# First projection turn of a half moved to the values' bank, and the beginning's row stacks dealt anew

**Trace summary.** The page is one execution under the profiler, slowest core; times in us unless marked ns, Lnnn a source line. Parts: engine busy times, 40 slices in busy tenths (PEclk is TensorE's granted clock), DMA queues, the critical chain, the costliest instruction groups (busy, mean ns, idle before and its releaser), DMA issues.

```text
span 737.7 us, 12339 instructions
## 1 busy us (share of the span) xinstructions
PE 665.9 (90%) x4445; PEld 157.8 (21%) x4445; DVE 660.5 (90%) x829; ACT 596.0 (81%) x1137; POOL 222.7 (30%) x370
## 2 busy tenths in 40 slices
PE   8888899999999999999899999999899998899931
PEld 2311122221111121222211221222211121122220
DVE  4689799999999999999999999999999999996387
ACT  5767688888888888898888888898888888889910
POOL 4941610311012415450142414450142113330513
PEclk9969999999999999999999999999999999999965
DMA  3163003333041103342061103342051100000401
GB/s 89 46 168 78 13 16 101 101 75 86 16 116 51 30 16 102 101 101 59 16 144 52 31 16 102 101 100 60 17 116 52 44 2 17 16 16 17 122 21 29
DMA packets 35720, 45.30 MB, mean 61 GB/s; under 512 B 7774, under 2 KB 17893, under 8 KB 35660
## 3 DMA queue, kind: packets, MB, share of 16 engines
q1 hardware_dynamic: 35084, 44.38, 22.6%
q10 hardware_dynamic: 576, 0.14, 0.1%
HBM read 21.77 MB, written 22.74 MB: 60 GB/s over the span
## 4 chain that ended last, share of the span: by engine, by line
PE 46%; DVE 43%; issue 5%; ACT 3%; POOL 3%; POOLq 0%; DVEq 0%; ACTq 0%
DVE neg_max L987 35%; PE psum L572 18%; PE psum L625 17%; PE psum L609 4%; ACT probs L940 2%; PE psum L641 2%; DVE stats L1033 1%; PE psum L661 1%; PE psum L681 1%; PE psum L689 1%; DVE amax L1056 1%; POOL res L1487 1%; PE psum L650 1%; DVE shift_turned L995 1%; DVE moments L1039 0%
## 5 line engine op out<-in xcount | busy, mean ns | idle before, releaser
L987 DVE TENSOR_REDUCE neg_max<-psum 128x1 f32<-128x1024 f32 x488 | 577.4, 1216 | 31.0 <-PE psum L572 26.1
L940 ACT ACTIVATE probs<-psum 128x512 f32<-128x512 f32 x1024 | 533.6, 607 | 84.4 <-PE psum L609 84.0
L609 PE MATMUL psum<-q_stack,k_stack 53*128 53x512 bf16 x1024 | 332.4, 388 | 2.1
L572 PE MATMUL psum<-k_stack,q_stack 51*128 51x512 bf16 x976 | 292.5, 386 | 34.5 <-DVE neg_max L987 21.0
L625 PE MATMUL psum<-probs,v_stage 128*32 128x512 f32 x2048 | 274.9, 609 | 1.0 <-ACT probs L940 0.8
L572 PEld LDWEIGHTS psum<-k_stack,q_stack 51*128 51x128 bf16 x976 | 56.5, 95 | 348.7 <-DVE neg_max L987 279.5
L1342 POOL TENSOR_TENSOR shift_parts<-neg_max,zeros 128x16 bf16<-128x16 f32 x31 | 6.8, 220 | 346.3 <-DVE neg_max L987 346.0
L609 PEld LDWEIGHTS psum<-q_stack,k_stack 53*128 53x128 bf16 x1024 | 71.6, 94 | 84.3 <-ACT probs L940 78.9
L625 PEld LDWEIGHTS psum<-probs,v_stage 128*32 128x32 f32 x2048 | 40.5, 108 | 71.6 <-issue 55.6
L1370 POOL TENSOR_TENSOR v_stage<-v_full,bias_all 128x32 f32<-128x32 f32 x128 | 27.3, 254 | 0.0
L853 ACT ACTIVATE rest<-psum 128x1024 bf16<-128x1024 bf16 (+2 forms) x6 | 4.5, 743 | 25.2 <-PE psum L672 25.2
(11 more groups left out here) (123 smaller groups left out, 364.1 us busy)
## 6 DMA issues: line engine op xcount, KB each, us to landing
head_outputs<-heads_sb SPq DMA_DIRECT2D x32, 256.0 KB, 2.0
q_stack<-query_rows SPq DMA_DIRECT2D x30, 192.0 KB, 3.9
k_stack<-key_rows_scratch SPq DMA_DIRECT2D x30, 192.0 KB, 5.5
query_rows<-q_parts SPq DMA_DIRECT2D x18, 256.0 KB
key_rows_scratch<-k_parts SPq DMA_DIRECT2D x18, 256.0 KB
x_res<-in_x SPq DMA_DIRECT2D x4, 512.0 KB, 6.9
xT<-in_xt SPq DMA_DIRECT2D x3, 512.0 KB, 5.1
numer<-head_outputs SPq DMA_DIRECT2D x3, 512.0 KB, 4.8
```

The lines of the kernel that those rows point to most:

```text
L572: mm = nc.tensor.matmul(max_slot(k)[:, kh, :], q_stack[rows, slot, head // 2, q0:q0 + 128], k_stack[rows, slot, head // 2, kh * 512:(kh + ...
L609: nc.tensor.matmul(ring(b, h, "exp", 2 * k + n), k_stack[rows, slot, head // 2, kt * 128:(kt + 1) * 128], q_stack[rows, slot, head // 2, q ...
L940: nc.scalar.activation(probs[:, k, n, :], ring(b, h, "exp", 2 * k + n), ACT.Exp)\
L987: nc.vector.tensor_reduce(neg_max[:, h % 2, column:column + 1], max_slot(k), op=ALU.max, axis=AX.XY, negate=True).then_inc(max_taken, 1)
```

**Timings so far.**

| | before |
|---|---|
| time, median of 3 | 738.35 us (738.33 to 740.17) |
| profiled execution, its own time | 739.49 us |
| its span | 737.7 us, mean granted clock 0.964 |
| PE busy | 665.9 us, 90% |
| DVE busy | 660.5 us, 90% |
| ACT busy | 596.0 us, 81% |
| POOL busy | 222.7 us, 30% |
| chain that ended last | PE 46%, DVE 43%, issue 5%, ACT 3%, POOL 3% |

**Computes.**

```python
def proj(W, b):
    return (jnp.einsum('bld,ed->ble', x, W) + b).reshape(B, L, H, hd)
q, k, v = proj(Wq, bq), proj(Wk, bk), proj(Wv, bv)
scores = jnp.einsum('bqhd,bkhd->bhqk', q, k) / math.sqrt(hd) + bias[None, :, None, :]
attn = jax.nn.softmax(scores, axis=-1)
out = jnp.einsum('bhqk,bkhd->bqhd', attn, v).reshape(B, L, D)
attended = jnp.einsum('bld,ed->ble', out, Wo) + bo
x = _layernorm(x + attended)
x_q, w_q = mxfp4_pseudo_quant(x, delta_act), mxfp4_pseudo_quant(weight, delta_w.reshape(-1, 1))
x = _layernorm(x + jnp.einsum('bsd,od->bso', x_q, w_q) + ffn_bias)
```

**Change tried.** The turn at step 6 (n = 0) is done at step 4 and writes bank 7 instead of a ring bank: it waits until the heads of the half before have been copied, and the half's first values' block, at step 5, waits until the turn's result has been copied. The turn at step 12 stays in the ring. In the beginning VectorE places row stacks 0 to 5 and negates both key halves, where GpSimd had placed 3 to 7; ScalarE makes all the middle parts; GpSimd places 6 and 7 and splits the first shift, which VectorE did; the projections in the beginning come two steps earlier, with their banks exchanged; the store of the first shift goes ahead of the queries' third part; and half of the weights' rounding moves from half 1 to the end of half 0.

```diff
-ROW_BANKS = [0, 2, 1, 0, 1, 0, 1, 0]
-FIRST_ROWS = 3
-STACKS_IN_LEAD = {1: 5, 4: 6, 6: 7}
-QUERIES_IN_LEAD, KEYS_IN_LEAD, VALUES_IN_LEAD = {9: 0, 10: 1}, {12: 0, 13: 1}, {16: 0, 18: 1}
+ROW_BANKS = [0, 2, 1, 0, 2, 1, 0, 1]
+PLACED_BY_VECTOR = 6
+STACKS_IN_LEAD = {1: 5, 3: 6, 5: 7}
+QUERIES_IN_LEAD, KEYS_IN_LEAD, VALUES_IN_LEAD = {7: 0, 8: 1}, {10: 0, 11: 1}, {14: 0, 16: 1}
...
-OWN_AT = (6, 12)
+OWN_AT = (4, 12)
...
-                if k in OWN_AT and own_work(b, h, OWN_AT.index(k)):
-                    yield b, h, "own", OWN_AT.index(k)
+                if k == OWN_AT[1] and own_work(b, h, 1):
+                    yield b, h, "own", 1
... (SyncE, first row: queries' parts)
                 for part, step in enumerate((1, 3, 4)):
+                    if own == 0 and part == 2:
+                        place_shift(0, 0)
...
-                if own == 0:
-                    place_shift(0, 0)
... (TensorE, weigh_values at kt == 0)
+                    if own_work(b, h, 0):
+                        wait_copied(b, h, 0)
... (TensorE, batch_row)
-                                dst, half = ring(b, h, "own", n), (n * KT // 2, (n + 1) * KT // 2)
-                                wait_bank((b, h, "own", n))
+                                half = (n * KT // 2, (n + 1) * KT // 2)
+                                if n == 0:
+                                    dst = head_sum
+                                    pe.wait_ge(heads_copied, b * HALVES + h)
+                                else:
+                                    dst = ring(b, h, "own", n)
+                                    wait_bank((b, h, "own", n))
... (ScalarE, the beginning's loop, after the excess of step m)
-                if m in STACKS_IN_LEAD:
-                    row_highs(STACKS_IN_LEAD[m])
+                if m == 1:
+                    row_mids(3)
+                if m == 2:
+                    row_mids(4)
+                    row_highs(5)
+                if m == 4:
+                    row_mids(5)
+                    row_highs(6)
+                if m == 6:
+                    row_mids(6)
+                    row_highs(7)
+                if m == 8:
+                    row_mids(7)
... (ScalarE, batch_row)
-                                src = ring(b, h, "own", n)
+                                src = ring(b, h, "own", n) if n == 1 else head_sum
... (VectorE, the beginning)
-            def split_first_shift():
-
-                dve.wait_ge(max_taken, PAIRS)
-                nc.vector.tensor_copy(shift_parts[:, 0:PAIRS], neg_max[:, 0, :]).then_inc(shift_hi, 1)
-                dve.wait_ge(shift_hi, 1)
-                nc.vector.tensor_tensor(shift_parts[:, PAIRS:2 * PAIRS], neg_max[:, 0, :], shift_parts[:, 0:PAIRS],
-                                        ALU.subtract).then_inc(shift_lo, 1)
+            def negate_keys(hp):
+
+                nc.vector.tensor_scalar(k_minus[:, hp, :], k_stack[:, 0, hp, 0:512], -1.0, None, ALU.mult)\
+                    .then_inc(k_negated[hp], 1)
...
             row_lefts(3)
+            row_lefts(4)
             for m in range(LEAD):
                 take_lead(m)
-                if m in (0, 2, 5, 7):
-                    row_lefts((0, 2, 5, 7).index(m) + 4)
-                if m == PAIRS - 1:
-                    split_first_shift()
+                if m == 1:
+                    place_rows(3)
+                    dve.wait_ge(rows_placed, 4)
+                    negate_keys(1)
+                if m == 2:
+                    place_rows(4)
+                if m == 3:
+                    row_lefts(5)
+                if m == 4:
+                    place_rows(5)
+                if m == 5:
+                    row_lefts(6)
+                if m == 7:
+                    row_lefts(7)
+                if m == PAIRS + 1:
                     shift_turn(0, 0)
... (GpSimd, split_parts, between the second and the third part)
+                if nb == 0 and n == 0:
+                    split_shift(0, 0)
... (GpSimd, the beginning)
-            for i in range(FIRST_ROWS, len(ROW_STACKS)):
-                row_mids(i)
+            for i in range(PLACED_BY_VECTOR, len(ROW_STACKS)):
                 place_rows(i)
```

More of the change, by code:

```diff
@@ L304, in layer @@
         rows_ready, rows_high, rows_left = sem("rows_ready"), sem("rows_high"), sem("rows_left")
-        rows_mid, rows_mid_g = sem("rows_mid"), sem("rows_mid_g")
+        rows_mid = sem("rows_mid")
         rows_placed, rows_placed_g = sem("rows_placed"), sem("rows_placed_g")
@@ L575, in max_half, with wait_copied @@
                     mm.then_inc(max_ready, 1)
[L577 to L586, removed]
+            def wait_copied(b, h, n):
                 nb, tb = b + 1, b - 1
-                if kind == "exp":
-                    pe.wait_ge(probs_ready, b * ROW_EXPS + h * EXPS + n + 1)
-                elif h == 1:
+                if h == 1:
                     pe.wait_ge(q_copied, 2 * nb + n + 1)
@@ L603, in wait_bank @@
                     pe.wait_ge(f_copied, 2 * tb + n + 1)
+            def wait_bank(turn):
+                if TURN_AT[turn] < 3:
+                    pe.wait_ge(max_taken, LEAD)
+                    return
+                earlier = earlier_turn(TURN_AT[turn])
+                if earlier is None:
+                    pe.wait_ge(max_taken, TOTAL_HALVES * PAIRS - (turn_bank(TURN_AT[turn]) < 2))
+                    return
+                b, h, kind, n = TURNS[earlier]
+                if kind == "exp":
+                    pe.wait_ge(probs_ready, b * ROW_EXPS + h * EXPS + n + 1)
+                else:
+                    wait_copied(b, h, n)
             def exp_half(b, h, k, n):
@@ L726, in _ @@
             project_rows(3)
-            pe.wait_ge(rows_left, 3)
+            pe.wait_ge(rows_left, 2)
             project_rows(4)
-            pe.wait_ge(rows_placed, FIRST_ROWS)
+            pe.wait_ge(rows_placed, 3)
             pe.wait_ge(k_negated[0], 1)
             for m in range(LEAD):
+                if m == 2:
+                    pe.wait_ge(rows_left, 5)
                 if m == 8:
-                    pe.wait_ge(rows_placed_g, 3)
+                    pe.wait_ge(rows_placed, 6)
                     pe.wait_ge(k_negated[1], 1)
                 if m == PAIRS:
-                    pe.wait_ge(rows_placed_g, 4)
+                    pe.wait_ge(rows_placed_g, 1)
                 if m == PAIRS + 2:
-                    pe.wait_ge(rows_placed_g, 5)
+                    pe.wait_ge(rows_placed_g, 2)
                 lead_max(m)
                 if m in STACKS_IN_LEAD:
-                    pe.wait_ge(rows_left, STACKS_IN_LEAD[m] - 1)
-                    project_rows(STACKS_IN_LEAD[m])
+                    i = STACKS_IN_LEAD[m]
+                    pe.wait_ge(rows_left, {5: 3, 6: 4, 7: 6}[i])
+                    project_rows(i)
                 if m in QUERIES_IN_LEAD:
@@ L746, in _ @@
                     pe.wait_ge(rows_left, 7 + n)
-                    project(0, psum[:, 1 - n, :], n, 0, q_ready)
+                    project(0, psum[:, n, :], n, 0, q_ready)
                 if m in KEYS_IN_LEAD:
@@ L750, in _ @@
                     pe.wait_ge(q_copied, n + 1)
-                    project(0, psum[:, 1 - n, :], n, 1, k_ready)
+                    project(0, psum[:, n, :], n, 1, k_ready)
                 if m in VALUES_IN_LEAD:
@@ L754, in _ @@
                     pe.wait_ge(k_copied, n + 1)
-                    project_values(0, psum[:, 1 - n, :], n)
+                    project_values(0, psum[:, n, :], n)
             pe.wait_ge(v_copied, 2)
@@ L891, in row_mids @@
                 act.wait_ge(rows_left, i + 1)
+                if i >= 4:
+                    act.wait_ge(rows_placed, i - 3)
                 nc.scalar.activation(row_mid(i), row_left(i), ACT.Identity,
@@ L921, in _ @@
                 nc.scalar.activation(lead_excess(m), lead_slot(m)[:, 1, :], ACT.Relu).then_inc(excess_ready, 1)
-                if m in STACKS_IN_LEAD:
-                    row_highs(STACKS_IN_LEAD[m])
+                if m == 1:
[11 more added lines that the diff above has]
+                    row_mids(7)
                 if m in QUERIES_IN_LEAD:
-                    copy_q(0, psum[:, 1 - QUERIES_IN_LEAD[m], :], QUERIES_IN_LEAD[m])
+                    copy_q(0, psum[:, QUERIES_IN_LEAD[m], :], QUERIES_IN_LEAD[m])
                 if m in KEYS_IN_LEAD:
-                    copy_k(0, psum[:, 1 - KEYS_IN_LEAD[m], :], KEYS_IN_LEAD[m])
+                    copy_k(0, psum[:, KEYS_IN_LEAD[m], :], KEYS_IN_LEAD[m])
                 if m in VALUES_IN_LEAD:
-                    copy_v(0, psum[:, 1 - VALUES_IN_LEAD[m], :], VALUES_IN_LEAD[m])
+                    copy_v(0, psum[:, VALUES_IN_LEAD[m], :], VALUES_IN_LEAD[m])
             def batch_row(b, first, last):
@@ L1189, in row_lefts @@
                 dve.wait_ge(rows_high, i + 1)
-                if i == 7:
-                    dve.wait_ge(rows_placed_g, 1)
```

(21 more changed lines are left out.)

**Effect.** New time over old: 1.0181, so slower.

| | before | after |
|---|---|---|
| time, median of 4 | 738.89 us (738.33 to 740.17) | 753.0 us (750.46 to 754.01) |
| ratio, 95% interval | | 1.0181 (1.0162 to 1.0201) |
| profiled execution, its own time | 739.49 us | 750.46 us |
| its span | 737.7 us | 748.6 us |
| PE, DVE, ACT, POOL busy | 665.9, 660.5, 596.0, 222.7 us | 666.9, 660.3, 598.9, 210.4 us |

The change makes the kernel slower by 1.8%. The time before is now the median of four runs, as one more was taken beside those of the changed kernel. No engine but GpSimd is busy over 3 us more or less, so most of the loss is waiting. The profiled execution after is the fastest of its four runs, so the traces, whose spans are 10.9 us apart, show less than the medians do, which are 14.1 us apart.

What follows compares the result with a forecast made beforehand. It took VectorE and TensorE in lockstep as the bound, TensorE's delays showing as VectorE idle time. 738.35 + 6 (turns) + 1 (stalls) - 3 (beginning) = about 742.3 us; predicted 742, range 736 to 747.

Steps and rivals of the forecast that it cites:

- TensorE and VectorE run in lockstep: In the body: VectorE's reduces come 1.2 us apart, TensorE at most two pairs ahead, so TensorE's delay shows as VectorE idle.
- a turn in the values' bank costs about 0.4 us more: Turn moved to step 4, between two waits: VectorE idle 0.7 and 0.6 us, 1.35 together against 0.94 before.
- Four turns fall where VectorE has normalisation work and lose nothing: Of the 19 moved turns, four lose nothing beside VectorE's normalisation work; the other fifteen lose about 6 us.
- I add 1 us for stalls there: Three turns of quantised rows come 2.4 us earlier, while GpSimd needs three passes after the rounder: 1 us of stalls.
- The beginning gains 3 us: Beginning: VectorE loses the first shift's split, GpSimd places fewer row stacks, VectorE three more; net 3 us off.
- The part that was expected to gain: Beginning: the first shift's split leaves VectorE (1.97 us cast, some 0.9 us rest); GpSimd places two row stacks, not five.
- The way to the other side: Turn at step 4 hides under the heads' copy's delay, 4 us saved over 19: 731 us; faster by over 0.3%: 0.25.

**Why the prediction was right in its direction and wrong in its size.**

The kernel became slower by 14 us, 738.9 to 753.0, where 742 was forecast and 747 was the upper end. The main cause is the moved turns: with the turns alone changed the kernel took 750.3 us, with everything but the turns 738.1. Within the turns it is the three of half 5, the quantised rows, which cost 7.1 us in the trace: with only those three put back to step 6 and the ring, the time fell to 743.4 us.

- *TensorE and VectorE run in lockstep, and a turn in the values' bank costs about 0.4 us more, because it stands between the heads' copy and the values' block.* Right. Measured from half to half, thirteen of the sixteen turns outside half 5 cost 0.36 to 0.46 us more, and VectorE's idle time around one of them is 1.27 us where 1.35 was worked out and 0.94 stood before. With the turns at the same step but in ring banks, ten of these thirteen cost 0.2 us less than before and three the same: the two waits on the bank are the price, not the step. The Trainium skill, PSUM — Partial Sum Buffer, section "PSUM bank collisions raise a hardware error", gives one reason why a lent bank needs both: two engines must not touch one bank and quadrant at a time, so semaphores have to guard it. No run here takes a guard away.
- *Four turns fall where VectorE has normalisation work and lose nothing.* Half right: where VectorE has such work at the turn, the turns of half 3 lost nothing (-0.09 and -0.08 us), but those of half 4 lost 0.37 and 0.38, as the others did. A third turn that lost nothing (-0.06), half 2 of batch row 0, turns the weights. The sixteen turns outside half 5 sum to 5.1 us, where the forecast had about 5 for them.
- *"I add 1 us for stalls there"*, for the quantised rows that come 2.4 us earlier. This is the step that failed: the stall on GpSimd was named, but the 1 us was not worked out from when GpSimd's passes end, and its size was wrong. The three turns cost 2.72, 2.82 and 1.60 us, 7.1 in all, of which the forecast had about 2 (three times 0.4, and 1). Three things add up. GpSimd's chain ends 1.28 us after TensorE gets there, which alone costs 0.9 us a turn (read with the turns in ring banks). The bank adds 0.7: the turn's copy is 1.02 us long for this tile, 0.60 for an ordinary one, and the values' block waits 0.67 us for it; that gives the 1.60 of batch row 3, where the granted clock stayed at 1.00. The clock adds 1.1 to 1.2 in batch rows 1 and 2: after two waits as long as those of row 3 it fell to 0.50 (1.2 GHz), and the block took 1.94 and 1.90 us instead of 1.07. With idle matmuls filling TensorE's first wait the block took 1.06 or 1.07 us in all three rows, and each lost 1.83 us. The Trainium skill, TensorE: Matmul & The Clock Gate, section "HAM oscillation — how this bites in real kernels", warns of a wait of TensorE that leaves the next tile to start at the low clock. Two of the three halves here agree, with GpSimd in the place of the page's DMA; the third, with the same waits, does not.
- *The beginning gains 3 us.* Wrong in size and in reason: all that is not the turns took 738.1 us, 0.7 less than before, with an interval that holds no change. Its one gain was overlooked: GpSimd's work on the weights and on two slots' values, which the change moved out of the way of a shift. Before, VectorE waited 3.01 us in half 1 for a shift that GpSimd split only behind that work; with that work alone moved the kernel took 735.9 us. The part that was expected to gain lost 2 to 3 us: VectorE was freed of the shift's split, but now places more row stacks in the middle of the maxima, TensorE waits 1.2 to 1.6 us three times for VectorE's work on a stack, and the first exponential starts 2.1 us later. TensorE's clock also fell in the beginning, but that does not explain it: with the new beginning and a mean clock of 0.93 TensorE still came to its first pair of scores 2.0 us later than before (clock 0.94), and with the old beginning and a clock of 0.89 no later at all. Which of the waits makes the loss is not shown; no run took them apart.
- *The way to the other side, that the turn hides under the heads' copy's delay and saves 0.2 us each.* It exists, but not with this bank: in ring banks at step 4 ten of the turns do save 0.2 us each. That kernel took 738.6 us, no different from before; the three turns of half 5 still lost 0.9 us each there.

Of the 10.7 us between 742.3 and 753.0, the traces give 5.3 to the turns, nearly all of it half 5's, and 1.7 to the beginning (1.3 us gained there, where 3 were forecast); 0.5 came with the fourth run of the kernel before. What stays open is the rest, 3.2 us: the traces show 10.9 us of the 14. The profiled run was the fastest of the four, and where the others spent 2.4 to 3.6 us more was not seen.

**What to carry to other kernels.**

A bank that is free for a while between two other users costs a wait at each end if it is lent, and in a pipeline that has no slack there both waits are paid each time; move the step and keep the bank, or the other way round, and measure the two apart. When work is moved earlier, look up for each of its kinds when its input is ready: here sixteen turns, whose inputs were there in time, cost 5.1 us together, and the three whose input was not cost 7.1. And a long wait of an engine in a chain of several can sit behind unrelated work in the queue of a helper engine: the one gain in this change, 3 us, was that reordering.

**What the runs showed of the hardware that was not expected.**

TensorE's granted clock fell to 0.50 in half 5 of batch rows 1 and 2 after waits of 1.28 or 1.27 us and 0.67 us with 1.1 us of work between them, and did not fall in batch row 3 after waits of 1.27 and 0.67 us. With the turns alone moved, the block behind the waits was again slow in rows 1 and 2 (1.93 us) and not in row 3 (1.06). In the first two places the next row's stacks were loading (DMA share 0.92 to 1.07), in the third nothing was (0.00 in the two stretches behind the turn); whether that has a part in it was not tried. In the beginning nothing was loading either time (DMA share 0.00), and the clock did both: after a wait of 2.28 us it stayed at 1.00 in the kernel before, and after one of 2.29 us at the same place it fell to 0.50 with the turns alone moved. So the length of one wait does not settle it. In half 5 itself the first wait alone did not bring the fall: with the turns in ring banks, where the block waits for no copy, the clock stayed at 1.00 behind a wait of 1.28 us, with a DMA share of 1.00. With six idle matmuls in the first wait it held as well, and the block took 1.07 and 1.06 us in batch rows 1 and 2.
